# Root of the variance spread by transposes, and the constant matmuls and squares of the layer-2 blocks put at other places

## The chip, the cores and the metric

The kernel runs on one core of one Trainium2 chip. The metric is the device time of one execution, in microseconds (us), as the median of the runs of one kernel. TensorE is called PE (its weight loads PEld), VectorE DVE, ScalarE ACT, SyncE SP. Everything is float32.

## The reference

A model of four layers works on a stream `x` of 2048 tokens by 128 features here (16 tiles of 128 tokens). Each layer has a mixer and a feed-forward part, and each part begins with a layer norm. The norm is

```python
def _layernorm(x, axis=-1, eps=1e-05):
    m = jnp.mean(x, axis=axis, keepdims=True)
    v = jnp.var(x, axis=axis, keepdims=True)
    return (x - m) / jnp.sqrt(v + eps)
...
h = _layernorm(x, axis=-1) * (1 + ca) + sa
x = x + ga * _L0_attn_ref(h, ...)
h = _layernorm(x, axis=-1) * (1 + cb) + sb
x = x + gb * _L0_ffn_ref(h, ...)
```

and the same for layers 1 to 3; the adapter of layer 1 has one norm more. The mixer of layer 2 is a scan over eight blocks, each with two layer norms of its own:

```python
q = jnp.einsum('nld,da->nla', x, Wq) + bq
k = jnp.einsum('nld,da->nla', x, Wk) + bk
v = jnp.einsum('nld,da->nla', x, Wv) + bv
Q = jax.nn.elu(q) + 1.0
K = jax.nn.elu(k) + 1.0
KV = jnp.einsum('nsh,nsh->nh', K, v)
Ksum = jnp.sum(K, axis=1)
Z = 1.0 / (Q * Ksum[:, None, :] + EPS_Z)
V = Q * KV[:, None, :] * Z
attn = jax.nn.gelu(jnp.einsum('nla,ad->nld', V, Wo) + bo)
x = _layernorm(attn + residual, ln1_s, ln1_b)
residual = x
h = jax.nn.gelu(jnp.einsum('nld,df->nlf', x, Wf1) + bf1)
ff = jax.nn.gelu(jnp.einsum('nlf,fd->nld', h, Wf2) + bf2)
x = _layernorm(ff + residual, ln2_s, ln2_b)
```

The mixer of layer 3 is a recurrence over the tokens, and takes most of the time.

## The kernel before

Activations lie with the 128 features over the partitions and the tokens along the free dimension, cut into four chunks of 512 (`NCH` is 4, `ch(j)` is chunk j) or 16 tiles of 128. The stages run one after the other; within one, each engine has its own program, and semaphores order them.

**A norm.** The mean over the features is a matmul with a matrix of 1/128 (`c.mean`), which DVE subtracts. ACT squares each chunk. The variance is made by matmuls with the squares of a tile as weights and one column of `c.mean` as moving data, so that the variance of token p of tile t stands in partition p, column t. DVE adds epsilon; ACT takes logarithm and exponential for the inverse root; DVE makes one Newton step, and the result is `rstd`, 128 partitions by 16. To scale the activations it has to stand along the free dimension, the same in all partitions. That is the spreading: for each tile, the column of `rstd` is broadcast to 128 columns and used as weights, and the identity is the moving data. Four tiles fill a PSUM bank, one chunk; DVE then multiplies the chunk by it and applies gain and shift. `stage_norm` does this nine times in the program (n0a to n3b, L239); `stage_blocks` has its own copy in `spread_rstd` (L1260 to L1267).

**A block of layer 2** (`stage_blocks`, `i` from 0 to 7). PE computes K, Q and V of each chunk (L1284); ACT and DVE make elu + 1 of them; `q_made` counts the finished chunks of Q. At the count of all four, PE begins four matmuls with the centring matrix on `h` (L1297), which take up the residual. When the sums are known, ACT makes the reciprocals (L1374, L1379), DVE makes `v` (L1500), PE multiplies by Wo (`attend`, L1289), ACT applies gelu (`activate`, L1383), PE adds the centred result (`centre_attention`, L1293) and DVE copies it into `h` (L1435). ACT squares the chunks (L1347), PE makes the variances (L1251), DVE and ACT make `rstd` (L1448 to L1455). This norm, number 2i, is called the even one here. After it come 16 units of the feed-forward part, each one matmul up (`up`, L1314), one gelu (L1412) and one matmul down (L1330). `finish` (L1404) is the gelu of a finished chunk, `add_out` (L1440) adds it to `h`, `mean_of` (L1319) computes its mean, `less_mean` (L1444) subtracts it. This norm, number 2i+1, is called the odd one. It is followed by the projections of the next block.

`fill` (L1258) is a matmul of constants, 128 by 128 by 512, into PSUM bank 1, and its result is never read. ACT needs one set of tables for logarithm and exponential and another for gelu, and `preload_act_table_set` loads one (L1355, L1391, L1394, L1398, L1419). The order on each engine is the order in the text of its program.

Of the kernel before, what the change touches and what calls it, by code (L numbers as in the profile page):

```python
# [10 lines left out]
P = 128  # L11
T = 2048
CH = 512
NCH = T // CH
# [54 lines left out]
def ch(j):  # L69
    return slice(j * CH, (j + 1) * CH)  # L70
# [137 lines left out]
def stage_norm(nc, c, name, x, out, gain, shift, eps):  # L208
# [5 lines left out]
    with Stage(nc, name) as st:  # L214
        sq = st.sb("sq", P, T)
        var, root, r2, ve, rstd = [st.sb(n, P, NT) for n in "var root r2 ve rstd".split()]
        mean = [st.ps(f"mean{j}", P, CH) for j in range(NCH)]
        p_var = st.ps("p_var", P, NT)
        p_r = [st.ps(f"p_r{b}", P, CH) for b in range(3)]
# [3 lines left out]
        with nc.Block() as block:  # L223
            @block.tensor
            def _(pe):
                for j in range(NCH):
                    nc.tensor.matmul(mean[j][:], c.mean, x[:, ch(j)], start=True, stop=True).then_inc(mean_done, 1)
                for t in range(NT):
                    if t % 4 == 0:
                        pe.wait_ge(squared, t // 4 + 1)  # L230
                    last = nc.tensor.matmul(p_var[:, t:t + 1], sq[:, t * P:(t + 1) * P], c.mean[:, 0:1], start=True, stop=True)
                last.then_inc(var_done, 1)
                pe.wait_ge(rstd_done, 1)
                for t in range(NT):
                    j = t // 4

                    if t == 12:
                        pe.wait_ge(scaled, 1)
                    last = nc.tensor.matmul(p_r[j % 3][:, (t % 4) * P:(t % 4 + 1) * P], rstd[:, t:t + 1].broadcast_to([P, P]),  # L239
                                            c.ident, start=True, stop=True)  # L240
                    if t % 4 == 3:
                        last.then_inc(spread, 1)

# [947 lines left out]
def stage_blocks(nc, c, h, weights):  # L1191
# [8 lines left out]
    with Stage(nc, "l2") as st:  # L1200
# [9 lines left out]
        var, root, half, rstd = [st.sb(n, P, NT) for n in "var root half rstd".split()]  # L1210
        bank = [st.ps(f"bank{b}", P, CH) for b in range(8)]
# [3 lines left out]
        p_rstd = bank[4:8]  # L1215
# [19 lines left out]
        with nc.Block() as block:  # L1235
# [11 lines left out]
            def _(pe):  # L1247
                def variance(m, j):
                    pe.wait_ge(squared, 4 * m + j + 1)
                    for t in range(4 * j, 4 * j + 4):  # L1250
                        last = nc.tensor.matmul(p_var[m % 2][:, t:t + 1], sq[:, t * P:(t + 1) * P], c.mean[:, 0:1],  # L1251
                                                start=True, stop=True)
                    if j == NCH - 1:
                        last.then_inc(var_done, 1)

                def fill():

                    nc.tensor.matmul(bank[1][:], c.mean, c.square, start=True, stop=True)  # L1258

                def spread_rstd(m):  # L1260
                    fill()
                    fill()
                    pe.wait_ge(rstd_done, m + 1)
                    for j in range(NCH):
                        for t in range(4):
                            last = nc.tensor.matmul(p_rstd[j][:, t * P:(t + 1) * P],
                                                    rstd[:, 4 * j + t:4 * j + t + 1].broadcast_to([P, P]), c.ident,  # L1267
                                                    start=True, stop=True)
                        last.then_inc(spread, 1)

                pe.wait_ge(centre_made, 1)
                for i in range(BLOCKS):
                    pe.wait_ge(w_in[i % 2], loads(i))
                    for u in range(3 * NCH):
                        j, n = divmod(u, 3)
# [5 lines left out]
                        if u >= 8:  # L1281
# [3 lines left out]
                                         start=True, stop=True).then_inc(projected, 1)  # L1285
# [5 lines left out]
                    def centre_attention(j):  # L1291
                        pe.wait_ge(activated, 4 * i + j + 1)
                        nc.tensor.matmul(p_cen[j][:], centre[:], low[:, ch(j)], start=False, stop=True).then_inc(cen_done, 1)  # L1293

                    pe.wait_ge(q_made, 4 * i + 4)
                    for j in range(NCH):
                        nc.tensor.matmul(p_cen[j][:], centre[:], h[:, ch(j)], start=True, stop=False)  # L1297
# [25 lines left out]
                    for u, (j, k) in enumerate(units):  # L1323
# [4 lines left out]
                        if k == 0 and j >= 2:  # L1328
                            pe.wait_ge(out_done, 4 * i + j - 1)
                        nc.tensor.matmul(p_out[j % 2][:], part(i, "Wf2")[:, k * P:(k + 1) * P], hid[u % 3][:],  # L1330
                                         start=(k == 0), stop=(k == FF - 1)).then_inc(summed, 1)
                        if k == 3 and j:
                            mean_of(j - 1)
                        if k == 0 and j >= 2:
                            variance(2 * i + 1, j - 2)
                    variance(2 * i + 1, NCH - 2)
                    fill()
                    mean_of(NCH - 1)
                    fill()
                    variance(2 * i + 1, NCH - 1)  # L1340
                    spread_rstd(2 * i + 1)

# [1 line left out]
            def _(act):  # L1344
                def square(m, j):
                    act.wait_ge(centred, 4 * m + j + 1)
                    nc.scalar.activation(sq[:, ch(j)], h[:, ch(j)], ACT.Square).then_inc(squared, 1)  # L1347

                def inverse_root(m):
                    act.wait_ge(var_read, m + 1)  # L1350
                    nc.scalar.activation(root[:], var[:], ACT.Ln).then_inc(rlog, 1)
                    act.wait_ge(rlog, m + 1)
                    nc.scalar.activation(root[:], root[:], ACT.Exp, scale=-0.5).then_inc(rroot, 1)

                nc.scalar.preload_act_table_set("natural_log_exp_and_others")  # L1355
                for i in range(BLOCKS):
# [34 lines left out]
                    nc.scalar.preload_act_table_set("gelu_apprx_tanh_and_others")  # L1391
                    for j in range(NCH):
                        activate(j)
                    nc.scalar.preload_act_table_set("natural_log_exp_and_others")  # L1394
                    for j in range(NCH):
                        square(2 * i, j)
                    inverse_root(2 * i)
                    nc.scalar.preload_act_table_set("gelu_apprx_tanh_and_others")  # L1398

# [899 lines left out]
```

## Time and profile before

| | |
|---|---|
| median of three runs | 9991.08 us (9980.09 to 9994.36) |
| profiled execution, time | 9990.35 us |
| profiled execution, span | 9988.6 us |
| mean granted TensorE clock | 0.944 of full |
| norm n0b, from `rstd` to the first scaling | 691.44 to 693.78 us |
| stage of the blocks | about 1260 to 1960 us |
| recurrence of layer 3 | about 2300 to 9760 us |

The page gives busy shares of each engine over the span and in 40 slices of some 250 us. The stage of the blocks covers slices 6 to 8. The recurrence is untouched by the change. In the timeline each row is a run of like instructions: its start, the time that it covers, engine, line, what it writes and reads, how many, and in brackets how long the engine had been idle before it and what it waited for. A matmul of float32 stands in the trace as two pairs of weight load and matmul.

### The profile page before, as it was taken

Reading aid. Unit: us, or ns where it says so; the run is one execution under the profiler, and the core shown is the slowest. Engines: PE = TensorE matmul, PEld = TensorE weight load, DVE = VectorE, ACT = ScalarE, POOL = GpSimd, SP = SyncE. Lnnn points to the kernel's source line nnn. Section 1 sums busy time; section 2 is a strip of 40 time slices with the busy share of each in tenths; the row PEclk is TensorE's granted clock in tenths of the full one; section 3 lists DMA queues with packets and bytes.
Section 4 is the critical chain, followed back from the end, with each engine's and each line's share of the span. In section 5 each row is a group of like instructions: output and inputs, shape, how many; then the busy total and the mean of one; then the engine's idle time right before and its main releaser. Section 6 shows DMA issues by size and latency. Waiting matters only on the chain. (4 is left out here: it accounts for less than half of the span.)

```text
span 9988.6 us, 146827 instructions
## 1 busy us (share of the span) xinstructions
PE 8463.7 (85%) x27582; PEld 4580.6 (46%) x27582; DVE 7765.6 (78%) x50227; ACT 5797.0 (58%) x36367; POOL 0.2 (0%) x4
## 2 busy tenths in 40 slices
PE   6879589825888888888888888888888888888886
PEld 5763344413444444444444444444444444444442
DVE  4543333367888888888888888888888888888884
ACT  2113144314666666667666667666667666666661
POOL 0000000000000000000000000000000000000000
PEclk8769699868999999999999999999999999999998
DMA  0000000000000000000000000000000000000000
GB/s 26 0 17 0 3 13 10 6 0 23 26 18 18 18 18 18 26 18 18 18 18 18 26 18 18 18 18 18 26 18 18 18 18 19 25 18 18 18 9 12
DMA packets 22072, 165.26 MB, mean 17 GB/s; under 512 B 5742, under 2 KB 10134, under 8 KB 12246
## 3 DMA queue, kind: packets, MB, share of 16 engines
q1 hardware_dynamic: 17803, 152.03, 3.9%
q14 instruction: 678, 5.55, 0.2%
q10 hardware_dynamic: 3403, 4.59, 0.1%
q8 instruction: 188, 3.08, 0.1%
HBM read 154.50 MB, written 2.11 MB: 16 GB/s over the span
## 5 line engine op out<-in xcount | busy, mean ns | idle before, releaser
L1869 PE MATMUL scan_carr<-top_constants 128*128 128x512 f32 x12288 | 5779.8, 606 | 0.0
L1869 PEld LDWEIGHTS scan_carr<-top_constants 128*128 128x128 f32 x12288 | 2179.2, 191 | 1959.7 <-issue 1959.7
L1865 PE MATMUL scan_carr<-scan_hist,top_constants 128*128 128x32 f32 x4096 | 836.8, 287 | 793.4 <-DVE scan_hist L2009 793.4
L1862 PEld LDWEIGHTS scan_carr<-top_constants 128*128 128x128 f32 x4096 | 778.4, 190 | 1048.8 <-issue 1048.8
L1865 PEld LDWEIGHTS scan_carr<-scan_hist,top_constants 128*128 128x128 f32 x4096 | 609.2, 188 | 1020.4 <-DVE scan_hist L2009 1020.4
L1910 ACT ACTIVATE scan_in_act<-scan_to_act 128x16 f32<-128x16 f32 x2048 | 344.1, 168 | 992.5 <-DVE scan_to_act L1978 992.5
L2009 DVE SCALAR_TENSOR_TENSOR scan_hist<-scan_rec,scan_ug 128x32 f32<-128x32 f32 x2048 | 394.2, 192 | 450.9 <-ACT scan_rec L1922 366.8
L1897 ACT ACTIVATE scan_to_dve<-scan_to_act 128x16 f32<-128x16 f32 x2048 | 344.1, 168 | 680.5 <-DVE scan_to_act L1963 680.5
L1862 PE MATMUL scan_carr<-top_constants 128*128 128x32 f32 x4096 | 623.6, 234 | 69.5 <-PEq L54 69.5
L1963 DVE TENSOR_TENSOR_SCAN scan_to_act<-scan_power 128x48 f32<-128x48 f32 x2048 | 546.0, 267 | 103.2
L1976 DVE TENSOR_TENSOR scan_pairs<-scan_to_dve,scan_units 128x32 f32<-128x32 f32 x4096 | 577.8, 183 | 0.0
L1793 DVE SCALAR_TENSOR_TENSOR scan_drive<-scan_rows,l3a_dtx,scan_eps 128x64 f32<-128x64 f32 x2048 | 517.4, 280 | 0.2 <-DMA scan_rows<-recurrence_rows 0.2
L1878 ACT ACTIVATE scan_t<-scan_rec 128x16 f32<-128x16 f32 x2048 | 442.2, 216 | 78.3 <-PEq L54 13.1
L1978 DVE TENSOR_TENSOR_SCAN scan_to_act<-scan_pairs 128x32 f32<-128x32 f32 x2048 | 477.3, 233 | 0.0
L1884 ACT ACTIVATE scan_csq<-scan_carr 128x32 f32<-128x32 f32 x2048 | 405.0, 198 | 120.1 <-PE scan_carr L1865 1.8
L1939 DVE TENSOR_TENSOR scan_v<-scan_hist,top_constants 128x32 f32<-128x32 f32 x2048 | 398.2, 194 | 78.9 <-PEq L54 2.9
L1985 DVE TENSOR_TENSOR scan_g<-scan_gu,scan_drive 128x32 f32<-128x32 f32 x2048 | 395.2, 193 | 71.7
L1943 DVE TENSOR_TENSOR scan_vm<-scan_v,scan_drive 128x64 f32<-128x64 f32 x2048 | 447.7, 219 | 0.0
L1942 DVE TENSOR_TENSOR scan_vsq<-scan_v 128x32 f32<-128x32 f32 x2048 | 392.9, 192 | 70.1 <-DVE scan_v L1939 0.2
L1981 DVE TENSOR_TENSOR_SCAN scan_to_act<-scan_pairs 128x32 f32<-128x32 f32 x2048 | 425.3, 208 | 0.0
L1966 DVE TENSOR_TENSOR scan_units<-scan_dots,scan_to_dve 128x64 f32<-128x64 f32 x2048 | 422.6, 206 | 0.0
L1880 ACT ACTIVATE scan_in_act<-scan_t 128x16 f32<-128x16 f32 x2048 | 383.9, 187 | 64.5
(628 smaller groups left out, 13951.4 us busy)
## 6 DMA issues: line engine op xcount, KB each, us to landing
scan_rows<-recurrence_rows SPq DMA_DIRECT2D x64, 2048.0 KB, 7.0
l_packed<-in_L_attn SPq DMA_DIRECT2D x8, 774.5 KB, 4.1
top_constants<-in_constants SPq DMA_DIRECT2D x1, 2239.0 KB, 11.2
l0f_w<-in_L_ffn_W SPq DMA_DIRECT2D x1, 2048.0 KB
l0f_w<-in_L_ffn_W ACTq DMA_DIRECT2D x1, 2048.0 KB
mod_w<-in_L_wmod SPq DMA_DIRECT2D x4, 384.0 KB, 4.8
l0a_w_in<-in_L_attn_W_in SPq DMA_DIRECT2D x1, 1160.0 KB, 5.4
top_x<-in_x ACTq DMA_DIRECT2D x1, 1024.0 KB, 10.2
```

The source lines that it names most:

```text
L1793: return nc.vector.scalar_tensor_tensor(out=drive[b][:, r].rearrange("p k n -> p (k n)"), in0=rows[b][:, r, 1:3].rearrange("p k n -> p (k ...
L1862: nc.tensor.matmul(carr[s % 2][:, 0:32], c.mean, c.eps32, start=True, stop=False)
L1865: nc.tensor.matmul(carr[s % 2][:, 0:32], c.mean, hist[b][:, r].rearrange("p c n -> p (c n)"), start=False, stop=True).then_inc(carrier, 1)
L1869: nc.tensor.matmul(carr[(s + 1) % 2][:], c.mean, c.square, start=True, stop=True)
L1878: nc.scalar.activation(t2[:], rec[:], ACT.Square, bias=-1.0).then_inc(t2_ready, 1)
L1884: nc.scalar.activation(flat(csq), carr[s % 2][:, 0:32], ACT.Square).then_inc(csq_ready, 1)
L1943: nc.vector.tensor_tensor(vm[:].rearrange("p k c n -> p k (c n)"), over(flat(v), 2), drive[b][:, r], ALU.mult).then_inc(vm_ready, 1)
L1963: nc.vector.tensor_tensor_scan(w, factor, summand, 0.0, ALU.mult, ALU.add).then_inc(w_ready, 1)
L1966: nc.vector.tensor_tensor(flat4(units), flat4(dots), over(rv, 4), ALU.mult).then_inc(units_ready, 1)
L1976: nc.vector.tensor_tensor(twice, over(mag, 2), over(units[:, k, 0], 2), ALU.add).then_inc(p_ready, 1)
L1978: nc.vector.tensor_tensor_scan(s_floor, pairs[:, 0, 0:32], pairs[:, 0, 32:64], 0.0, ALU.mult, ALU.add).then_inc(s_ready, 1)
L1981: nc.vector.tensor_tensor_scan(s_dir, pairs[:, 1, 0:32], pairs[:, 1, 32:64], 0.0, ALU.mult, ALU.add).then_inc(s_ready, 1)
```

## The change

The spreading uses `nc.tensor.transpose` in place of a matmul, with the same operands, in `stage_norm` and in `stage_blocks`. In `stage_blocks` one of the two fills ahead of the wait for `rstd` goes; three fills into bank 4 are added between the third and the fourth chunk of Q; at the end of the feed-forward part `variance` of the last chunk but one goes behind `mean_of` of the last, and the fill between `mean_of` and the last `variance` goes; and the four squares of the even norm go ahead of the table load.

```diff
@@ stage_norm, PE
-                    last = nc.tensor.matmul(p_r[j % 3][:, (t % 4) * P:(t % 4 + 1) * P], rstd[:, t:t + 1].broadcast_to([P, P]),
-                                            c.ident, start=True, stop=True)
+                    last = nc.tensor.transpose(p_r[j % 3][:, (t % 4) * P:(t % 4 + 1) * P], rstd[:, t:t + 1].broadcast_to([P, P]),
+                                               c.ident)
@@ stage_blocks, PE
-                def fill():
+                def fill(b=1):
 
-                    nc.tensor.matmul(bank[1][:], c.mean, c.square, start=True, stop=True)
+                    nc.tensor.matmul(bank[b][:], c.mean, c.square, start=True, stop=True)
 
                 def spread_rstd(m):
-                    fill()
                     fill()
                     pe.wait_ge(rstd_done, m + 1)
                     for j in range(NCH):
                         for t in range(4):
-                            last = nc.tensor.matmul(p_rstd[j][:, t * P:(t + 1) * P],
-                                                    rstd[:, 4 * j + t:4 * j + t + 1].broadcast_to([P, P]), c.ident,
-                                                    start=True, stop=True)
+                            last = nc.tensor.transpose(p_rstd[j][:, t * P:(t + 1) * P],
+                                                       rstd[:, 4 * j + t:4 * j + t + 1].broadcast_to([P, P]), c.ident)
                         last.then_inc(spread, 1)
...
+                    pe.wait_ge(q_made, 4 * i + 3)
+                    for k in range(3):
+                        fill(4)
                     pe.wait_ge(q_made, 4 * i + 4)
...
-                    variance(2 * i + 1, NCH - 2)
                     fill()
                     mean_of(NCH - 1)
-                    fill()
+                    variance(2 * i + 1, NCH - 2)
                     variance(2 * i + 1, NCH - 1)
                     spread_rstd(2 * i + 1)
@@ stage_blocks, ACT
-                    nc.scalar.preload_act_table_set("natural_log_exp_and_others")
                     for j in range(NCH):
                         square(2 * i, j)
+                    nc.scalar.preload_act_table_set("natural_log_exp_and_others")
                     inverse_root(2 * i)
```

## Rows read from the trace of the kernel before

**Rows 1.** Timeline, the even norm of block 1.

```profile
1376.34 1.28 ACT L1394 ACT_TABLE_LOAD   x1
1376.37 0.30 PEld L1293 LDWEIGHTS l_bank<-l_low,l_centre 128*128 128x128 f32 x2 [0.75 <-ACT l_low L1383]
...
1377.63 2.19 ACT L1347 ACTIVATE l_sq<-top_h 128x512 f32<-128x512 f32 x4
...
1378.32 4.65 PE L1251 MATMUL l_bank<-top_constants,l_sq 128*128 128x1 f32 x32 [0.82 <-ACT l_sq L1347]
...
1382.82 3.76 PE L1258 MATMUL l_bank<-top_constants 128*128 128x512 f32 x4
...
1384.12 0.17 DVE L1455 SCALAR_TENSOR_TENSOR l_rstd<-l_half,l_root 128x16 f32<-128x16 f32 x1
...
1386.38 4.39 PE L1266 MATMUL l_bank<-top_constants,l_rstd 128*128 128x128 f32 x32
...
1388.13 0.69 DVE L1459 TENSOR_TENSOR top_h<-top_h,l_bank 128x512 f32<-128x512 f32 x1 [3.83 <-PE l_bank L1266]
...
1390.50 0.30 PEld L1314 LDWEIGHTS l_bank<-top_h,l_packed 128*128 128x128 f32 x2
```

**Rows 2.** Waits of the blocks' stage: who waited for what, us in all, times, longest.

```profile
DVE top_h L1459 <- PE l_bank L1266: 41.2, 16, 4.0
...
ACT l_low L1383 <- PE l_bank L1289: 22.6, 20, 2.3
```

**Rows 3.** Timeline, transposes: a pair, four, and sixteen.

```profile
100.20 0.38 PE L415 MATMUL ssm_ps_x<-top_constants,ssm_xcc 128*128 128x128 f32 x2
...
2032.10 1.11 PE L1641 MATMUL fp_p_q<-top_constants,fp_q 128*128 128x128 f32 x4 [11.49 <-DVE fp_q L1553]
...
2066.46 3.61 PE L1691 MATMUL fp_p_h<-top_constants,fp_hq 128*88 128x128 f32 x16 [24.66 <-PEq L1627]
```

**Rows 4.** Windows: length, busy us of PE, PEld, DVE, ACT, POOL, then clock.

```profile
2070.00:2071.00 1.00, 0.22 (x2) 0.15 (x2) 0.69 (x1) 0.00 (x0) 0.00 (x0) 0.79 0.00 0
...
1384.00:1387.50 3.50, 3.50 (x10) 1.95 (x9) 0.26 (x2) 0.97 (x1) 0.00 (x0) 0.50 0.00 0
...
327.00:352.00 25.00, 20.55 (x90) 19.32 (x90) 10.42 (x33) 3.59 (x12) 0.00 (x0) 0.50 0.00 0
```

**Rows 5.** Timeline, end of block 1's feed-forward part and its odd norm.

```profile
1421.58 1.02 PE L1319 MATMUL l_bank<-top_h,top_constants 128*128 128x512 f32 x2
...
1422.64 0.69 DVE L1444 TENSOR_TENSOR top_h<-top_h,l_bank 128x512 f32<-128x512 f32 x1 [3.67 <-PE l_bank L1319]
...
1423.38 0.68 DVE L1440 TENSOR_TENSOR top_h<-top_h,l_out 128x512 f32<-128x512 f32 x1
...
1429.07 0.69 DVE L1444 TENSOR_TENSOR top_h<-top_h,l_bank 128x512 f32<-128x512 f32 x1 [5.00 <-PE l_bank L1319]
1429.79 0.63 ACT L1347 ACTIVATE l_sq<-top_h 128x512 f32<-128x512 f32 x1 [5.38 <-DVE top_h L1444]
1430.47 0.97 PEld L1251 LDWEIGHTS l_bank<-top_constants,l_sq 128*128 128x128 f32 x8 [1.41 <-ACT l_sq L1347]
...
1431.56 0.17 DVE L1448 TENSOR_SCALAR l_var<-l_bank 128x16 f32<-128x16 f32 x1 [1.81 <-PE l_bank L1251]
...
1434.28 0.69 DVE L1459 TENSOR_TENSOR top_h<-top_h,l_bank 128x512 f32<-128x512 f32 x1 [1.42 <-PE l_bank L1266]
```

**Rows 6.** Timeline, last sum and variance of the odd norms of blocks 0 and 7.

```profile
1338.92 0.69 DVE L1440 TENSOR_TENSOR top_h<-top_h,l_out 128x512 f32<-128x512 f32 x1
...
1345.41 0.17 DVE L1448 TENSOR_SCALAR l_var<-l_bank 128x16 f32<-128x16 f32 x1 [1.80 <-PE l_bank L1251]
...
1941.89 0.68 DVE L1440 TENSOR_TENSOR top_h<-top_h,l_out 128x512 f32<-128x512 f32 x1
...
1950.21 0.17 DVE L1448 TENSOR_SCALAR l_var<-l_bank 128x16 f32<-128x16 f32 x1 [1.80 <-PE l_bank L1251]
```

**Rows 7.** One source line, L239: who waited for the nine norms' spreading, us, times.

```profile
  DVE top_h L271: 17.3, 15
```

## The prediction

> **What bounds the kernel now.** I began with the page. The recurrence of layer 3 holds three quarters of the span, and no edit touches it. What the change can win lies in the nine norms and in the some 700 us of layer 2's blocks. For those I read the timeline, block by block, around the two norms that each block has; the waits of that stage; one source line at a time for the spreading; and the granted clock in short windows. The reader should see three things.
>
> First, around a norm everything is serial. In the even norm of block 1 [rows 1] ACT loads tables for 1.28 us before the first square at 1377.63, though it had finished its last gelu at 1376.3; PE has nothing else and starts the variances at 1378.32. The variances end at 1382.8. Then come four matmul instructions of constants, at 0.85 us each because the clock is at half there (1.2 GHz; granted clock 0.50 [rows 4]); `rstd` is ready at 1384.29, and the spreading behind the constants starts only at 1386.38. The first scaling starts at 1388.13 and the feed-forward part at 1390.50, when PE has got through all 32 spreading instructions. DVE waited 41.2 us for the spreading over the 16 block norms [rows 2].
>
> Second, at the end of the feed-forward part [rows 5] the last sum (L1440) starts at 1423.38 and is there at 1424.07, but `mean_of` stands on PE behind a variance that waits for a square, which waits for a table load. It gets its subtraction to start at 1429.07 only.
>
> Third, the clock falls in these stretches and comes back during the fills and the spreading.
>
> **The change, part by part.**
>
> *Squares ahead of the table load, even norm.* The first square can start at 1376.34 in place of 1377.63. PE is then held by `centre_attention` of the last chunk, whose weights load at 1376.37 and which takes two passes of 0.43 us; the variances start at about 1377.2, 1.1 us sooner than at 1378.32 [rows 1]. They take 4.5 us for four chunks, so the squares, 0.55 us apart, keep ahead. The table load moves into those 4.5 us (say 1379.1 to 1380.4) and is hidden by them; were they gone it would cost its 1.28 us. 8 x 1.1 = 9 us. Bounds 6 and 10.
>
> *Fill and spreading, even norm.* From `rstd` (start of L1455) to the weights of the first `up` is 6.38 us in block 1. Over the eight blocks: of the 41.2 us of waits, 8 x 1.42 belong to the odd norms [rows 2, 5], which leaves 3.7 us for an even one, and with the 0.17 us of L1455 itself and the 2.37 us from first scaling to `up` [rows 1] it is 6.3 us. Afterwards: one fill, begun 1.3 us before L1455 starts, lasts 1.7 us at half clock and ends 0.4 us after that start, so it is just about as long as the wait for `rstd`. A transpose is one instruction pair, not two: four take 1.11 us in all, 0.23 us apart, and sixteen 3.61 us, both at half clock; the only warm pair is 0.11 us apart [rows 3]. So all sixteen at half clock end 4.1 us after L1455 starts. All at full clock they would take 1.9 us (0.12 us, the pace of the warm spreading pairs, 4.39 us for 32 less the slow start [rows 1]), and then DVE sets the pace: fill until 0.3 us after, 0.9 us to the first scaling, 1.3 us for a chunk, 2.5 us. Which one depends on the clock. The busy stretch starts with the fill, and in block 1 the clock was still at half 1384.0 to 1387.5, 3.5 us of it all PE, and full from 1388 on: 5 us from the first constant matmul. With the same 3.4 to 6 us, most of the transposes are cold and few of the matmuls up. I take 3.7 us with those few included. 8 x (6.3 - 3.7) = 21 us; bounds 8 x (6.3 - 4.6) = 14 and 8 x (6.3 - 2.5) = 30. The feed-forward part behind it is paced by PE, so what is won there stays won.
>
> *Order at the end of the feed-forward part, odd norm.* From the start of the last sum to the variance's reading is 6.49 us in block 0 and 8.32 in block 7 [rows 6], 8.18 in block 1; the mean of the eight is 7.7. Afterwards, with the distances of [rows 5]: sum 0.69, then 1.06 from the start of the mean to the subtraction (1421.58 to 1422.64), 0.72 to the square, 0.68 to the variance, 1.09 to L1448: with two semaphore steps 4.3 us at full clock, 5.1 with the mean's two passes at half. The fill in front of `mean_of` falls into PE's wait for the sum (0.9 us of it), as do variance and square of the third chunk into that of the subtraction. I take 4.5: 8 x 3.2 = 26 us. Bounds 8 x 2.2 = 18 and 8 x 3.4 = 27.
>
> *Fill and spreading, odd norm.* Here the old kernel was warm: DVE waited 1.42 us only [rows 5], and the projections came 4.0 us after L1455 began. Afterwards PE has done little but variances and one mean for some 4 us, and I expect the clock at half: 4.1 us, and part of the projections slow, against 2.5 us if it stays full. Projections are followed by a stretch that DVE and ACT pace, so a slow first one costs about a microsecond. I take a gain of 0.3 us: 8 x 0.3 = 2 us, bounds -8 and 12.
>
> *Nine norms of `stage_norm`.* DVE waited 17.3 us in 15 cases in seven of the norms [rows 7], 2.5 a norm. With four transposes at half clock ahead of the first scaling it waits 1.2 and never again, since a chunk on DVE takes 1.2 us and four transposes 0.9. 9 x 1.2 = 11 us. PE then does less before the next stage, which may start at half clock; I take 4 us off for all. Net 7, bounds 2 and 12.
>
> *Three fills before the last Q.* They come where PE has nothing, after the projections, and take 2.6 us at full clock, the time of one chunk of Q on DVE. If cold they take 5.1 us and hold the centring matmuls back by 2.5, which `attend` then would feel in part. ACT waited 22.6 us for `attend` [rows 2], mostly the fixed order of attend and centre. I take +0.5 us for all blocks: bounds -8 and 8.
>
> The rule that speaks against the change: sixteen transposes had PE to themselves from 2066.46 to 2070.07, after 24.66 us of idleness [rows 3], and the clock rose within the window 2070 to 2071, mean 0.79 [rows 4]; nothing but transposes had come before it. The Trainium skill ("TensorE: Matmul & The Clock Gate", Part 4: PE-mode transpose) says the opposite, that transposes do not count as activity for the full clock. By that rule the sum would be 41 us smaller (the second rival); the trace disagrees, with that one clear case.
>
> Sum: 9 + 21 + 26 + 2 + 7 + 0.5 = 65.5 us, almost all in layer 2. Against the profiled execution's own 9990.35 us, which is within 1 us of the median 9991.08, this gives 9925 us.
>
> **The rivals.**
>
> *Less is won* (0.10). The steps hold, but each hits the next wait: ACT's order, DVE's biases of the next block ahead of the last sum. With all low bounds but those of the fills and the odd spreading, 6 + 14 + 18 + 0 + 2 = 40, so 9950 us. For it: DVE's queue is in fixed order. Against: in [rows 1, 5] DVE idles before each step.
>
> *Transposes do not hold the clock up* (0.10). Then after each of the 16 block norms the clock rises only 3.4 to 6.8 us after the dense matmuls have begun, and half of that is lost, 2.55 us: 41 us, so 9966 us. For it: PE does less real work now. Against: the rise at 2070.
>
> *Slower: the clock stays low for long in every block* (0.03). With less constant work the bursts around the norms may leave PE at half rate well into the feed-forward part. In layer 0 it stayed at 0.50 for 25 us with PE busy 20.55 of them [rows 4], in bursts. Each microsecond at half clock in a stretch that PE paces costs 0.5. It decides from 65.5 / 16 x 2 = 8.2 us more of half clock per norm; with 12 us it is 96 us, so 10021 us. Against: the feed-forward part is one dense run of PE, and every such run here has come back to full clock.
>
> *The transposes run as slowly as the matmuls* (0.04), since the broadcast weights are another operand form than those of [rows 3]. Then 11 us in the norms and about 1.7 us in each even norm are lost, 25 us: 9950 us.
>
> **How the numbers follow.** The forecast, 9925 us with its own range of 9905 to 9945, has 0.73. Two runs differ from each other by some tenths of a per cent; 0.2% (20 us) is about what a measurement of this kernel can tell from no change. The range goes from the high bounds (10 + 30 + 27 + 12 + 12 = 91 without the three fills, 9899; all of them at once is unlikely, so 9903) to 9958, which takes in both cases at 9950 and leaves out the rest of the second rival. Faster than 9971: the forecast, the small gain, the slow transposes, and most of the clock rival, 0.93; within 0.2% 0.04; slower 0.03.
>
> **What would show it.** In the timeline of the changed kernel: L1347 directly behind L1383, variance 1.1 us sooner; L1266's successor as 16 instructions at 0.12 to 0.23 us, first scaling 1.2 to 1.6 us after L1455 starts; `up` 2.5 to 4.1 us after it; L1448 4.3 to 5.1 us after the last L1440; one wait of 1.2 us at L271 per norm. The prediction is wrong if the granted clock is at 0.5 for 10 us or more behind the norms, or if `attend` becomes later than the table load.

## The result, and the profile after

The changed kernel takes 9898.51 us (median of 4 runs, 9895.13 to 9900.51) against 9989.79 us before (4 runs, 9980.09 to 9994.36): a ratio of 0.991, 95% interval 0.9892 to 0.9927. It is 91 us faster. The sign was forecast; the size was not. 9898.5 lies 4.5 us below the range, and 26 us below the 9925 us forecast.

The profiled execution has a span of 9898.1 us, 90.5 less than before. From the start of one norm's spreading to that of the next, the time went here (us; the nine norms are n0a to n3b, and a stretch holds the part behind the spreading of the norm that it starts with):

```
stretch                 before   after   difference
start to n0a              46.0    47.4      +1.4
n0a to n0b (mixer 0)     645.7   635.8      -9.9
n0b to n1a               348.2   347.3      -0.9
n1a to n1b               136.3   133.2      -3.1
n1b to n1c                27.1    27.3      +0.2
n1c to n2a                47.6    44.6      -3.0
n2a to n2b (the blocks)  723.7   651.7     -72.0
n2b to n3a               291.1   287.6      -3.5
n3a to n3b (recurrence) 7498.7  7497.6      -1.1
n3b to the end           224.2   225.6      +1.4
```

Within the blocks, the means of the eight blocks, read from the timeline. "cen" is the first L1297, "act" the first L1383, "var" the first variance matmul, V the reading of the variances (L1448), R the start of L1455, "up" and "proj" the weights of the first such matmul:

```
kernel       proj>cen cen>act act>var var>V  V>R  R>up  up>add add>V  V>R  R>proj
before         13.92   7.10    7.37   4.90  1.12  6.36  32.87  7.68  1.12  3.97
after          14.00   6.98    6.39   3.87  1.12  3.31  33.00  4.52  1.12  3.27
x8              +0.7   -0.9    -7.8   -8.2   0.0 -24.4   +1.1 -25.3   0.0  -5.6
```

The last block has no projections behind it; in the last column, here and below, the start of its third L1459 stands for them. The seven others alone have a mean of 3.97 us before and 3.20 after, 5.4 us in all.

The timeline of the changed kernel, even norm of block 1, answers to [rows 1]:

```profile
1353.46 1.66 ACT L1347 ACTIVATE l_sq<-top_h 128x512 f32<-128x512 f32 x3
...
1354.58 3.63 PE L1251 MATMUL l_bank<-top_constants,l_sq 128*128 128x1 f32 x32
...
1356.15 1.28 ACT L1396 ACT_TABLE_LOAD   x1
...
1358.07 1.89 PE L1258 MATMUL l_bank<-top_constants 128*128 128x512 f32 x2
1358.24 0.17 DVE L1448 TENSOR_SCALAR l_var<-l_bank 128x16 f32<-128x16 f32 x1 [2.77 <-PE l_bank L1251]
...
1359.37 0.18 DVE L1455 SCALAR_TENSOR_TENSOR l_rstd<-l_half,l_root 128x16 f32<-128x16 f32 x1
...
1359.75 2.85 PE L1265 MATMUL l_bank<-top_constants,l_rstd 128*128 128x128 f32 x16
...
1360.85 0.69 DVE L1459 TENSOR_TENSOR top_h<-top_h,l_bank 128x512 f32<-128x512 f32 x1 [1.30 <-PE l_bank L1265]
...
1362.33 0.30 PEld L1315 LDWEIGHTS l_bank<-top_h,l_packed 128*128 128x128 f32 x2
```

Squares first, the table load hidden behind the variances, half the instructions in the spreading, `up` 2.96 us after L1455 starts in place of 6.38. The reader should also see what I had not: the 32 variance matmuls cover 3.63 us and not 4.65. They are the same instructions. Over the eight blocks var>V is 3.86 to 5.79 us before and 3.66 to 4.54 after.

The odd norm of block 1, same view, answers to [rows 5]:

```profile
1395.21 0.69 DVE L1440 TENSOR_TENSOR top_h<-top_h,l_out 128x512 f32<-128x512 f32 x1
...
1395.95 1.12 PE L1320 MATMUL l_bank<-top_h,top_constants 128*128 128x512 f32 x2 [0.66 <-DVE top_h L1440]
...
1397.12 0.69 DVE L1444 TENSOR_TENSOR top_h<-top_h,l_bank 128x512 f32<-128x512 f32 x1 [1.22 <-PE l_bank L1320]
1397.84 0.63 ACT L1347 ACTIVATE l_sq<-top_h 128x512 f32<-128x512 f32 x1 [1.60 <-DVE top_h L1444]
1398.52 1.26 PE L1251 MATMUL l_bank<-top_constants,l_sq 128*128 128x1 f32 x8 [0.66 <-ACT l_sq L1347]
...
1399.82 0.17 DVE L1448 TENSOR_SCALAR l_var<-l_bank 128x16 f32<-128x16 f32 x1 [2.02 <-PE l_bank L1251]
...
1402.59 0.69 DVE L1459 TENSOR_TENSOR top_h<-top_h,l_bank 128x512 f32<-128x512 f32 x1 [1.47 <-PE l_bank L1265]
```

From the last sum to L1448 it is 4.61 us here against 8.18 before. `mean_of` now waits for the sum alone.

The waits of the blocks' stage, as in [rows 2] (us in all, times, longest), and below them who waited for the nine norms' spreading, as in [rows 7]:

```profile
ACT l_low L1383 <- PE l_bank L1287: 21.9, 16, 2.2
...
DVE top_h L1459 <- PE l_bank L1265: 21.6, 16, 1.5
```

```profile
  DVE top_h L271: 8.5, 7
  DVE l1f_z L271: 1.2, 1
  DVE l1a_hp L271: 1.2, 1
```

DVE waits 21.6 us for the spreading of the blocks in place of 41.2, and once in each norm, 1.2 us.

### The profile page after: what moved, and what is told of

Same layout as the page of the kernel before. It is cut to its first block and busy times, and to the rows that moved or that the text cites. A ratio compares the mean times of both kernels' runs of the same rounds, so it can differ in the third digit from the quotient of the medians.

```text
span 9898.1 us, 146027 instructions
## 1 busy us (share of the span) xinstructions
PE 8393.6 (85%) x27182; PEld 4519.9 (46%) x27182; DVE 7765.6 (78%) x50227; ACT 5790.9 (59%) x36367; POOL 0.2 (0%) x4
## 5 line engine op out<-in xcount | busy, mean ns | idle before, releaser
L1878 ACT ACTIVATE scan_t<-scan_rec 128x16 f32<-128x16 f32 x2048 | 441.9, 216 | 78.5 <-PEq L54 13.1
## 6 DMA issues: line engine op xcount, KB each, us to landing
top_constants<-in_constants SPq DMA_DIRECT2D x1, 2239.0 KB, 11.4
```

The lines of the kernel that those rows point to most:

```text
L1878: nc.scalar.activation(t2[:], rec[:], ACT.Square, bias=-1.0).then_inc(t2_ready, 1)
```

## The experiments

Two questions are on the clock: do transposes bring it back, and why did the variances become shorter? Windows of the changed kernel: length, busy us of PE, PEld, DVE, ACT, POOL, then the granted clock.

```profile
47.40:50.80 3.40, 3.36 (x16) 3.27 (x16) 2.14 (x4) 0.00 (x0) 0.00 (x0) 0.50 0.00 0
51.00:52.00 1.00, 0.10 (x1) 0.00 (x0) 0.96 (x3) 0.00 (x0) 0.00 (x0) 1.00 0.00 0
683.20:686.90 3.70, 3.67 (x16) 3.27 (x16) 2.47 (x5) 0.00 (x0) 0.00 (x0) 0.50 0.00 0
687.00:690.00 3.00, 0.00 (x0) 0.00 (x0) 2.09 (x4) 0.00 (x0) 0.00 (x0) 0.50 0.00 0
1354.60:1358.00 3.40, 3.40 (x33) 3.40 (x31) 0.69 (x1) 2.43 (x3) 0.00 (x0) 1.00 0.00 0
1358.20:1361.50 3.30, 3.30 (x12) 2.08 (x12) 1.36 (x5) 1.72 (x3) 0.00 (x0) 0.51 0.00 0
1362.00:1365.00 3.00, 3.00 (x12) 1.58 (x11) 2.93 (x6) 1.33 (x2) 0.00 (x0) 1.00 0.00 0
```

The same view of the kernel before, over the variances of block 1's even norm:

```profile
1378.40:1382.80 4.40, 4.40 (x32) 4.40 (x33) 0.00 (x0) 1.42 (x3) 0.00 (x0) 0.79 0.00 0
```

In norm n0a sixteen transposes had PE to themselves, and the clock was full behind them. In n0b they had it too, and it stayed at half. So transposes can bring the clock back, and do not always. The variances run at full clock all through in the changed kernel's block 1 (1.00), and in part at half before (0.79).

All experiments are read by the stretch n2a to n2b, 723.7 us before and 651.7 after, besides the time. Each was profiled once. The last column is the median of the kernel before in the same session (four sessions, on four chips): 9964.54 to 9981.11 us there, 9989.79 in the first. So a time is to be compared with its own neighbour only, and most are single executions. The recurrence, which no edit touches, takes 7485.7 to 7501.4 us in these profiles, more of a difference than most edits make; the stretch leaves it out.

```
kernel           stretch  act>var  var>V  R>up  add>V  R>proj    time us   before there
before            723.7    7.37    4.90   6.36   7.68   3.97     9990.35       9989.79
before_again      716.9    7.80    4.50   5.94   7.35   3.96     9985.61       9981.11
squares           716.9    6.82    4.26   6.08   8.20   3.96     9973.58       9964.54
one_fill_only     717.0    7.59    5.16   5.21   7.56   3.80     9969.51       9970.33
order_only        699.8    7.37    4.12   5.92   4.40   5.44     9964.77       9981.11
transposes        688.6    7.37    4.37   4.28   7.22   2.65     9927.64       9964.54
norms_only        716.4    7.58   4.78   5.87   7.35   3.96     9959.92       9977.62
after             651.7    6.39    3.87   3.31   4.52   3.27     9899.94       9989.79
after_again       651.6    6.39    3.94   3.28   4.56   3.26     9888.53       9981.11
late_table        665.8    7.16    4.79   3.34   4.54   3.35     9898.84       9964.54
order_back        665.5    6.61    3.79   3.14   6.94   2.73     9907.98       9977.62
matmul_spread     689.8    7.66    3.82   4.94   4.39   5.32     9949.89       9964.54
two_fills         668.2    7.24    3.88   4.27   4.54   3.47     9908.85       9970.33
no_fill           661.3    6.18    3.70   3.48   4.39   3.30     9902.52       9970.33
half_fill         658.4    6.80    3.82   3.19   4.46   3.46     9900.76       9981.11
no_q_fills        654.6    6.18    4.04   3.30   4.59   3.32     9893.14       9970.33
blocks_only       652.6    6.61   3.80   3.24   4.53   3.29     9917.91       9977.62
```

### The same kernels once more

No edit.

> The kernel before, unchanged, profiled once more. How much do its stages differ between two executions? Theory: the stage of layer 0's mixer, 645.7 us in the first profile and 634.9 to 645.7 in those of nine other kernels that leave it alone, takes different values by where the clock's falls lie in its loop, so it may be anywhere from 634 to 646 here. The stretch n2a to n2b stays within 5 us of 723.7. Rival (the changes act on layer 0's mixer): it is 645 to 646 again.

> The changed kernel once more, timed against the kernel before. Theory: ratio 0.991, the stretch n2a to n2b within 5 us of 651.7, layer 0's mixer anywhere from 634 to 646. Rival (part of the 91 us was the chance of two executions): ratio 0.993 or more, which is my sum.

Measured: the kernel before gave 716.9 us in the blocks, so its own stretch differs by 7 us between two executions; more than the 5 expected, and an uncertainty of every single edit below. Its mixer took 646.0 us, near the first value, which fits the rival as well. The changed kernel gave 651.6 us in the blocks (651.7 at first), its mixer 632.4 us, and a ratio of 0.9912 (0.9895 to 0.9928). The gain is no chance of one pair, and my sum's ratio of 0.9934 lies outside both intervals.

### Squares ahead of the table load, alone and undone

```diff
-                    nc.scalar.preload_act_table_set("natural_log_exp_and_others")
                     for j in range(NCH):
                         square(2 * i, j)
+                    nc.scalar.preload_act_table_set("natural_log_exp_and_others")
```

> The kernel before with one edit alone: the four squares of the even norm ahead of the table load. Measured by the stretch from the first spreading instruction of norm n2a to that of n2b, which was 723.7 us before and 651.7 in the changed kernel. Theory (the dead time ahead of the variances also lets the clock fall while they run): the variances start 1.0 us sooner and, warm for longer, take 3.9 us in place of 4.9, so the stretch is 16 us shorter (708). Rival, as I had predicted: only the start moves, the variances keep 4.9 us, 8 to 9 us shorter (715).

> The changed kernel with the table load back ahead of the four squares. Theory: the variances of the even norm start 1.0 us later and take 4.9 us in place of 3.9, since the clock falls in them: the stretch from n2a to n2b is 16 us longer than 651.7 (668). Rival (it is the other edits, above all the fills ahead of the last Q, that keep the clock up in the variances): they stay at 3.9 us and the stretch is 8 us longer (660).

Alone it gave 716.9 us: 7 less than the first execution of before, nothing against the second. Taken out of the changed kernel it costs 14 us. The timeline of late_table, block 1's even norm, shows both halves of that:

```profile
1353.89 1.28 ACT L1394 ACT_TABLE_LOAD   x1
1355.18 2.19 ACT L1347 ACTIVATE l_sq<-top_h 128x512 f32<-128x512 f32 x4
...
1355.86 5.32 PE L1251 MATMUL l_bank<-top_constants,l_sq 128*128 128x1 f32 x32 [0.81 <-ACT l_sq L1347]
...
1361.22 0.17 DVE L1448 TENSOR_SCALAR l_var<-l_bank 128x16 f32<-128x16 f32 x1 [5.45 <-PE l_bank L1251]
```

PE is idle for 0.81 us ahead of the variances, and they cover 5.32 us where the changed kernel's cover 3.63. Over eight blocks act>var is 0.77 us longer and var>V 0.92: 13.5 of the 14.1 us. So here the theory's two halves hold in size: the variances begin 1 us later and also last longer. How the second comes about the falls of the clock show. They come 9.0 to 10.6 us after the first L1383 in late_table and 8.7 to 10.4 in seven blocks of the changed kernel (12.1 in the eighth, where the clock had already been at half once in the attention). So the dead time doesn't bring the fall sooner: the fall comes at about the same place, and the variances, begun later, have more of themselves behind it. The time, 9898.84 us, does not show the 14 us against the 9899.94 of the changed kernel, since the recurrence was 11.9 us shorter in this execution. As a statement on the edit alone it fell: on the kernel before, act>var and var>V together went from 12.27 us to 11.08, 9.5 us over eight blocks, and 4 us of it went again in add>V (8.20 against 7.68, 8.18 us in all blocks instead of 6.49 in some), where the clock fell at other places. The edit is worth 0 to 7 us on one kernel and 14 on the other.

### The transposes, alone and undone

```diff
-                            last = nc.tensor.matmul(p_rstd[j][:, t * P:(t + 1) * P],
-                                                    rstd[:, 4 * j + t:4 * j + t + 1].broadcast_to([P, P]), c.ident,
-                                                    start=True, stop=True)
+                            last = nc.tensor.transpose(p_rstd[j][:, t * P:(t + 1) * P],
+                                                       rstd[:, 4 * j + t:4 * j + t + 1].broadcast_to([P, P]), c.ident)
```

and the same in `stage_norm`.

> The kernel before with the transposes alone, in the nine norms and in the blocks; both fills ahead of the spreading stay. Nine norms: the wait of DVE for the spreading goes from 2.4 to 1.2 us each. Blocks, theory: the even norm keeps its two fills at half clock (3.4 us), so its first scaling comes only about 1 us sooner and its first matmul up 1 to 2 us sooner, 8 x 1.5 = 12 us; in the odd norm, warm, 8 x 1.3 = 10 us. Stretch n2a to n2b 700 us. Rival (transposes do not keep the clock up, so it stays at half into the dense matmuls): the gain in the blocks is under 5 us, 720 us, and the granted clock is at 0.5 for 3.4 us and more after the first matmul up.

> The changed kernel with matmuls in place of the transposes everywhere; fill count and order stay as changed. Theory: two instruction pairs for one, PE ends the 32 about 2 us later in both norms of a block and the first scaling is 0.5 to 0.9 us later: 16 x 1.6 = 26 us in the blocks (678) and 11 us in the nine norms. Rival (the transposes' gain is given back at half clock): the blocks lose under 10 us (660).

28 to 35 us were won alone, 38 lost when undone, both more than the 22 and 26 expected, and both rivals fell. With matmuls in the changed kernel one sees why:

```profile
1378.23 5.01 PE L1265 MATMUL l_bank<-top_constants,l_rstd 128*128 128x128 f32 x32
...
1382.97 0.30 PEld L1316 LDWEIGHTS l_bank<-top_h,l_packed 128*128 128x128 f32 x2
```

With one fill the 32 matmuls begin at half clock and cover 5.01 us, against 4.39 in [rows 1]; `up` can't start before their end. The mean of R>up is 4.94 us against 3.31 with transposes, and R>proj 5.32 against 3.27: 29 us. Another 10 are in act>var, 7.66 us against 6.39: it is 7.88 us in seven of eight blocks, where the clock is at half for 3.4 us of the attention, and 6.18 us in seven of eight in the changed kernel, where it isn't. Up>add and add>V give 2 us back. The transposes are the shorter ones at either clock (sixteen take 1.9 to 3.7 us in these runs, 32 matmuls 3.7 to 5.5), but part of the 38 us is where the clock falls elsewhere in the block, which the expectation did not count.

### Number and size of the fills ahead of the spreading

```diff
                 def spread_rstd(m):
-                    fill()
                     fill()
```

on the kernel before is one_fill_only; the changed kernel with both fills is two_fills, with none no_fill, with one of 256 columns half_fill.

> The kernel before with one fill in place of two ahead of the spreading, and nothing else. Theory: the matmul spreading of the even norm starts 1.7 us sooner (its two fills ran at half clock), that of the odd norm 0.2 us sooner: 8 x 1.9 = 15 us, so 709 in place of 723.7. Rival: what is won at the start is lost at half clock in the spreading and the first matmuls up: under 5 us (720).

> The changed kernel with two fills ahead of the spreading in place of one. Theory: the second one only holds the transposes up, 0.9 us at full clock and 1.7 at half, in both norms: 16 x 1.2 = 19 us longer, 671. Rival: it brings the clock back sooner, so that transposes and first matmuls run warm, and the stretch is under 8 us longer (657).

> The changed kernel with no fill ahead of the spreading. Theory: at half clock the fill ends 0.3 us after rstd is there, so 0.3 us is won in most norms, and lost again where the clock comes back later, since PE is idle for 1.4 us more: within 4 us of 651.7. Rival 1 (the fill is what brings the clock back): the clock is at 0.5 for 3.4 us longer in most norms and the stretch is 10 to 25 us longer. Rival 2 (it does nothing): 4 to 5 us shorter.

> The changed kernel with a fill of 256 columns in place of 512 ahead of the spreading, a try at a version better than both. At half clock the full one ends 0.3 us after rstd. Theory: 0.3 us less in the norms at half clock and no later return of the clock, 651.7 - 3 = 649. Rival (as without any fill, which made the stretch 661.3): the clock returns later in the even norms, 655 or more.

The second fill costs 16.5 us in the changed kernel, near the theory's 19. Alone on the kernel before its removal gave 0 to 7 us, not 15: R>up fell by 1.15 us (9 us over eight), while act>var and var>V rose by 0.2 and 0.3 against the first execution. No fill at all costs 9.6 us. No_fill, timeline of block 1 from the transposes on, and its windows:

```profile
1362.20 3.67 PE L1264 MATMUL l_bank<-top_constants,l_rstd 128*128 128x128 f32 x16 [1.39 <-DVE l_rstd L1454]
...
1365.66 3.80 PE L1314 MATMUL l_bank<-top_h,l_packed 128*128 128x512 f32 x6
```

```profile
1361.20:1368.00 6.80, 5.80 (x19) 4.48 (x20) 5.03 (x11) 1.95 (x4) 0.00 (x0) 0.52 0.00 0
1368.00:1370.00 2.00, 2.00 (x6) 0.95 (x5) 0.15 (x1) 1.49 (x3) 0.00 (x0) 1.00 0.00 0
```

PE is idle for 1.39 us, the transposes are cold from first to last, and the first six matmuls up cover 3.80 us where six take 2.74 at full clock. The clock is full from about 1368 on only; with one fill (the changed kernel) it was full again by 1362, less than 4 us behind the start of the fill. Over eight blocks R>up is 1.4 us longer than after and up>add 9.0. That is the first rival, just under its lower end. The half fill gave 658.4 us and a ratio of 0.9924 (0.9907 to 0.9940): 7 us more in the blocks, and its four executions (9899.47 to 9907.45 us) all lie above the four of the changed kernel in the same session (9887.20 to 9895.95). That is the rival's number, but not its reason: in the even norms R>up is 0.12 us shorter than after, and up>add 0.08 longer. What is lost lies in act>var (6.80 us against 6.39, three blocks at 7.8 to 7.9) and in the stretch from the projections to the centring, 14.39 us against 14.00; why it falls there no run shows. One full fill is the best of the four by these profiles.

### The order at the end of the feed-forward part, alone and undone

```diff
-                    variance(2 * i + 1, NCH - 2)
                     fill()
                     mean_of(NCH - 1)
-                    fill()
+                    variance(2 * i + 1, NCH - 2)
                     variance(2 * i + 1, NCH - 1)
```

> The kernel before with the new order at the end of the feed-forward part alone (mean of the last chunk ahead of the variance of the third, one fill fewer). Theory: the distance from the last sum to the variance goes from 7.7 to 4.5 us, and the rest of the block stays: the stretch n2a to n2b is 25 us shorter, 699. Rival (what is won is lost again where the clock now falls): under 15 us shorter, 709 or more, with the loss in the variances or between rstd and the first matmul up.

> The changed kernel with the old order at the end of the feed-forward part (variance of the third chunk ahead of the last mean, fill before the last variance). Theory: last sum to variance goes from 4.5 back to 7.5 us, and the rest stays: 651.7 + 25 = 677. Rival (the new order's gain holds only in part, as alone on the kernel before, where 2 us a block came back between rstd and the projections): 651.7 + 12 = 664.

Add>V fell to 4.40 us in every block of order_only, 26 us in all, as computed. But the old fills and spreading behind it now meet the clock at half in seven of eight blocks. Order_only, block 0:

```profile
1340.88 3.61 PE L1258 MATMUL l_bank<-top_constants 128*128 128x512 f32 x4
1344.29 3.82 PE L1266 MATMUL l_bank<-top_constants,l_rstd 128*128 128x128 f32 x32
...
1347.84 0.30 PEld L1284 LDWEIGHTS l_bank<-top_h,l_packed 128*128 128x128 f32 x2
```

The two fills cover 3.61 us; they took 1.96 us in block 0 before. R>proj is 5.44 us against 3.97 (3.97 in block 1, 5.6 to 5.7 in the others), 12 us lost. What is left is 17 us against the second execution of before and 24 against the first. Undone in the changed kernel it costs 14 us, near the rival: add>V is 2.42 us longer (19 us), and 4 us come back in R>proj, 2.73 us against 3.27. All sixteen transposes ran at full clock in six of its eight odd norms, and in none of the changed kernel's; whether the second fill or the order does that no run separates.

### The three fills ahead of the last Q

```diff
-                    pe.wait_ge(q_made, 4 * i + 3)
-                    for k in range(3):
-                        fill(4)
```

> The changed kernel without the three fills ahead of the last chunk of Q. The stretch n2a to n2b was 651.7 us with them. The variances of the even norm took 3.9 us there against 4.9 before, which my sum did not have. Theory A: these fills keep the clock up until the variances, so without them the clock falls in the wait for Q in all blocks, the variances take 4.5 us and more, and the stretch is 5 to 8 us longer (658). Theory B: the fills do nothing for the variances, which are warm because they begin right behind the dense work; the clock falls in the wait for Q but ACT paces there, and the stretch is 1 us longer (653).

The stretch was 2.9 us longer, between the theories; cen>act rose from 6.98 to 7.21 us and var>V from 3.87 to 4.04, 3.2 us over eight, while act>var fell from 6.39 to 6.18 and up>add by 0.14, 2.8 us; the rest is in smaller changes of the other distances. The clock falls in the wait for Q again (0.50 from 1338 to 1341 in its block 1), and the variances take 3.66 to 3.77 us in five of eight blocks, as many as in the changed kernel. So theory B is mostly right, and its 1 us too small: these fills are not what made the variances short. Its single time of 9893.14 us is no evidence that it is faster: after_again took 9888.53 in another run.

### Norms and blocks apart

```diff
-                    last = nc.tensor.matmul(p_r[j % 3][:, (t % 4) * P:(t % 4 + 1) * P], rstd[:, t:t + 1].broadcast_to([P, P]),
-                                            c.ident, start=True, stop=True)
+                    last = nc.tensor.transpose(p_r[j % 3][:, (t % 4) * P:(t % 4 + 1) * P], rstd[:, t:t + 1].broadcast_to([P, P]),
+                                               c.ident)
```

> The kernel before with the transposes in the nine norms of stage_norm alone; the blocks stay. I had taken 11 us for the norms and 4 us off for stages that start at half clock. Theory A (nothing is lost behind them, and some later stages gain): outside layer 0's mixer and the blocks, the stages ffn0, memory, adapter and fp4 together are 10 to 13 us shorter, of which five norms hold 6. Theory B (my deduction): they are 4 us shorter or less. The blocks stay at 717 to 724, the time at a ratio of 0.998 to 0.999.

> The changed kernel with matmuls in the nine norms; all edits of the blocks stay. Theory: the stretch n2a to n2b is 652 + 1.3 (norm n2a) = 653 us. Rival (the blocks' extra gain over my sum came from the clock's phase that the shorter norms set): 658 us or more.

norms_only has the transposes in `stage_norm` alone, and blocks_only is the changed kernel with matmuls there. The first is 0.9979 (0.9970 to 0.9989) of before, 21 us by the ratio (10 to 30) and 18 us by the medians of 10 and 13 runs, just beyond what I had expected of it (0.998 to 0.999) and two to three times my net 7. Its blocks took 716.4 us, as in the second execution of before. Its five stretches from n0b to n2a and from n2b to n3a sum to 838.9 us, against 850.3 in both executions of before: 11.4 us less, of which the five norms' own parts hold 6.8 (from the start of L268, which makes `rstd`, to the end of the last L273, 7.55 us on average of the nine norms before and 6.19 after). Over all kernels these stretches sum to 849.2 to 850.7 us with matmuls (7 kernels) and 835.7 to 841.8 with transposes (10). Theory A holds for the five together. They do not gain alike: in all ten kernels with transposes n1b to n1c is as long as with matmuls (27.0 to 27.4 us against 27.1 to 27.2), so the norm's own gain came to nothing there, while n1a to n1b fell from 136.2 to 132.6 to 133.7 us and n1c to n2a from 47.6 to 44.4 to 45.1, about twice the norm's own part. blocks_only gave 652.6 us in the blocks, the theory's 653; the rival fell, and in this execution the blocks' gain did not depend on the norms ahead.

## Why the prediction was wrong

**The steps in the blocks that held.** Squares: variances 1.0 us sooner per block (1.1 predicted). Order: 25.3 us for 26. Fill and spreading of the even norm: 24.4 for 21, in its bounds of 14 to 30; the sixteen transposes are as long as their rows said, 3.6 us at half clock; they follow each other by 0.21 us there and not by 0.23, since the 3.61 us of [rows 3] hold the longer last one, and by 0.11 at full. Three fills, 0.5 predicted: cen>act is 0.9 us shorter and proj>cen 0.7 longer, and taken out alone they cost 2.9. The reasons held in the first three; for the fills the runs are too close to the noise. One bound was mis-worked: the 18 us of the order go with 5.5 us, while the 5.1 us worked out ahead of it give 21.

**The step that failed in the blocks.** "They take 4.5 us for four chunks": I moved the variances and kept their duration, though I had said that the clock falls in these stretches. They went from 4.90 us between first matmul and reading to 3.87, 8.2 us over eight blocks (5.0 against the second execution of before, 4.50 us), a term that the sum does not have and no bound held. late_table shows that in the changed kernel it is real and belongs to the same edit: put the table load back, and 0.92 us a block returns with the 0.77 of dead time. On the kernel before it is not shown apart: squares has 4.26 us, but order_only has 4.12 and transposes 4.37 without that edit. The odd norm's spreading, 2 us predicted, gave 5.6: I had taken 4.1 us, all at half clock, and a loss in the projections, but part of the transposes ran at full in seven of eight odd norms (all sixteen at half in block 3), and it was 2.96 to 3.75 us from L1455 to the projections. These two terms and the even norm's 3.4 us are 15.2 us; the squares and the order gave 1.9 less than predicted, proj>cen and up>add became 1.8 longer, and what is left are the 12 us by which 58.5 became 70.5 (the 72.0 without norm n2a).

**The step that failed behind the norms.** "PE then does less before the next stage, which may start at half clock; I take 4 us off for all." The gross gain of the norms was right: 1.36 us each, 12.3 us for 11. Behind them nothing was lost in sum; the five stretches won 3.5 us more than their norms in the first pair and 4.6 in norms_only. It comes from the stretches behind n1a, n1c and n2b, while behind n1b the norm's 1.36 us were lost again. Part of it lies ahead of `rstd` in the next norm: from its first mean matmul to `rstd`, n1b is 1.6 us shorter after, n1c 1.5 longer and n1a 1.9 longer, which nearly makes up what the stretches ending there have beside the 1.36 us in the first two cases. The rest within the stages is not resolved.

**What was no step of mine.** Layer 0's mixer was 9.9 us shorter in the profiled pair, 1.4 of it norm n0a. Its loop of sixteen iterations has periods of 34.0, 35.7, 37.3 and 40.5 us, as the falls of the clock meet it: before six, two, three and four of them, after nine, one, one and four. Six other kernels with matmuls in the norms gave 634.9 to 646.0 us, nine other ones with transposes 632.4 to 641.9. The ranges overlap, the means (642.8 of seven, 638.4 of ten) differ by 4.4 us. So, if the difference of the means is the change's, some 5 us of this pair's 9.9 were the draw; whether the shorter norm n0a shifts the mean beyond its own 1.4 us stays open.

In sum, the 25 us between 65.5 and the 90.5 of the spans: 12 in the blocks, 7.3 in and behind the norms (14.3 with those of n0a, n2a and n3a, for 7 net), 8.5 in the mixer, less 2.8 at the two ends. The stretch of the blocks before was itself drawn at 723.7 and again at 716.9, so up to 7 of the 12 may be the choice of execution. The range was too narrow besides: its lower end of 9903 us stood above the 9899 of all high bounds, as their coming together was called unlikely, and it had no room for a duration that changes with the clock nor for the mixer, whose code the change leaves alone. 9898.5 is near 9899 by other terms than those bounds.

**The rivals.** "Transposes do not hold the clock up", with the rule of the Trainium skill ("TensorE: Matmul & The Clock Gate", Part 4: PE-mode transpose), did not come: of 3.40 us, transposes held PE for 3.36 at 47.4 to 50.8 us, and the clock was full right behind. The loss of 41 us was to come from a clock that rises 3.4 to 6.8 us after the dense matmuls have begun; in the changed kernel it was full again from 1.1 us before the first `up` to 1.1 us after it, and from 1.4 before the first projection to 0.6 after, and the spreading's own terms came out above the forecast. Norm n0b, where the same sixteen left it at half, says that they don't suffice everywhere. The slow transposes did not come either. The slower case needed 8.2 us more of half clock a norm; in the changed kernel the clock fell once behind the start of the variances of a norm, for 3.4 us in 12 of 16 and 6.8 in four. "Less is won" was the wrong way.

## What to carry to other kernels

Where the clock falls and rises around a stretch, an instruction that is moved changes its duration too. Cost it at both clocks, and keep both ends in the range. Dead time ahead of the variances was paid twice in the changed kernel, 0.77 us a block as idle time and 0.92 as more of their work behind the fall of the clock.

An edit's worth alone on the old kernel and its worth when taken out of the new one are two numbers: the table load 0 to 7 against 14 us, the order 17 to 24 against 14, the second fill 0 to 7 against 16.5. Profile the unchanged kernel twice before reading a few us out of one pair.

Try the number and size of constant matmuls; more is not better. One full one ahead of the spreading beat none by 10 us, half of one by 7, and two by 16.5, each by one profile of the blocks.

## What the runs showed of the hardware that was not expected

The matmuls of 128 by 1, which keep PE busy for all of 4.40 us by the window above, do not keep the clock up: in all sixteen even norms before and after it fell within them or at most 0.6 us behind them, 1.4 to 4.2 us after the first (mean clock 0.79 over that window before), and those behind the fall take longer. How much the idle time of the attention ahead of them has to do with it is not separated.

With matmuls in the spreading of the changed kernel, six of the seven distances from one block's first projection to the next's are 81.8 to 82.1 us, and without a fill six are 78.1 to 78.5: the period of the program settles on one at which the clock's falls meet the same instructions each time. In the changed kernel it does not settle, 76.2 to 80.3 us. So a change of under a microsecond in one block may return as one or two in the next.
